# Early maxima rows, early value loads and 75 extra identity matmuls in a hybrid attention kernel on eight cores

## The chip, the cores and the metric

One Trainium2 chip, eight cores, one launch. The batch has 2 sequences of 2048 tokens; core `4b+o` owns chunk `o` (512 tokens) of sequence `b` and computes the first two layers for the whole sequence itself, its own chunk first, so no core waits for another. The metric is the device time of the slowest core in microseconds.

## The reference, cut to what matters

```python
x = x + attn_a(layernorm(x))   # 16 heads of 16; each token sees 44 offsets: 0..40, 96, 128, 384; softmax; gain; w_out
x = x + ffn(layernorm(x))      # 8 weight groups, one per chunk, linear: W2 (W1 x + b1) + b2
x = x + attn_b(layernorm(x))   # full attention over all 2048 tokens of a sequence, rope, 16 heads
x = x + ffn(layernorm(x))
# x: (2, 2048, 256) float32
```

## The kernel before

It has two stages with a barrier of all engines between them.

**Local stage** (`local_stage`). Four chunks, 0 to 3. For each: layer norm, projections q, k, v; `products` (24 slots of elementwise q times shifted k, done in part by VectorE, L1145, and in part by GpSimd, L712, and summed by TensorE, L811); `scores`, then eight units of `logits`, `soft`, `weights` (softmax over the 44 offsets); `skew_out`/`skew_in` (each unit's band goes through DRAM and comes back sheared, L646, L651); `turn` (transposes, L909), `pv` (weights by values, L922), `y` (output projection, L822), then the tail: `add`, norm, `t_turn`, `ffn`, `update`, norm, `t_turn`, `qk`, `values`, `rotate`, `rest`, `last` (the keys are stored, L1014), `store_values` (L669). Each engine walks a list written out by hand (`SP_ORDER`, `POOL_ORDER`, `PE_ORDER`, `ACT_ORDER`, `DVE_ORDER`); an entry `3:ffn.1` is chunk 3, step ffn, part 1. Semaphores keep them correct in any order; an engine that reaches a step whose input isn't there waits, with all that is behind it.

**Work ahead.** The full attention wants, for each query, the largest score. A unit of that is one float16 matmul of 48 rows by 512 keys (L390) and a maximum over the 512 columns (L1218 in the local stage, L1677 in the next). 84 of the 256 units are done in the local stage as `3:ahead.0` to `3:ahead.41`, two in each. They need keys and queries loaded back from DRAM: `load_keys.0` loads the keys of chunks 0 and 1 and then all queries (L399), since the query tile `qs` also holds the constant `sj` that the products use; `load_keys.1` loads the keys of chunk 2.

**Full attention** (`full_attention`). Four rounds y over groups of heads, each over 16 key tiles kt: two score matmul pairs (L1520), exp on ScalarE (L1656), eight weigh matmuls in two parts (L1538), and the remaining 172 units of maxima in between. Scores carry the negative maximum as two extra rows of `qs`; making these is `max_rows(r)`: three small VectorE steps (L357 to L360), a transpose (L1490), a copy (L1695) and two small DMAs (L1443). `max_rows(0)` uses the maxima over chunks 0 to 2, which are known when the stage begins; nothing of round 0 can start before its rows have landed. The keys of chunk 3 are loaded at the start of the stage, six DMAs of L380, and TensorE waits for them at kt = 2 (`KEYS_FROM`). The values come in four loads (L1436), the first ahead of the keys on the queue, three behind the rows.

Of the kernel before, what the change touches and what calls it, by code (L numbers as in the profile page):

```python
# [106 lines left out]
VW = HD + 1  # L107

# [7 lines left out]
    1:load_v96.1 1:skew_in.3 0:load_angles.0 1:skew_out.4 2:load_v96.0 1:skew_out.5 1:skew_in.4-5 1:skew_out.6-7
    1:skew_in.6-7 1:load_tail.0 2:skew_out.0-1 2:load_v64.0 2:skew_in.0-1 1:load_angles.0 2:skew_out.2-3 2:load_v96.1
    2:skew_in.2-3 2:load_v64.1 2:skew_out.4-5 2:skew_in.4 3:load_v96.0 2:skew_in.5 2:skew_out.6 2:load_tail.0 2:skew_out.7
    2:skew_in.6 3:load_v64.0 2:skew_in.7 0:store_values.0 3:skew_out.0-1 3:load_v96.1 3:skew_in.0-1 3:skew_out.2-3
    1:store_values.0 2:load_angles.0 3:skew_in.2-3 3:load_keys.0 3:skew_out.4-5 3:load_v64.1 3:skew_in.4-5 3:load_keys.1  # L120
# [12 lines left out]
    0:products.3 0:fold_out.0 0:products.4 0:k.1 0:products.5-7 0:q.1 0:fold.4 0:products.8-11 0:fold.5 0:logits.0 0:fold.6
    0:products.12-13 1:h_turn.0 0:products.14-15 1:h_turn.1 0:logits.1 0:fold.7 0:fold_out.1 0:products.16-17 1:k.0
    0:products.18 0:logits.2 0:products.19 0:fold.8-9 0:products.20 1:q.0 0:logits.3 0:products.21-23 0:turn.0 0:logits.4
    0:fold.10 1:products.0 0:pv.0 1:products.1-2 0:turn.1 0:fold.11 0:pv.1 1:v.0 0:logits.5 1:products.3 1:v.1 1:products.4
    0:fold_out.2 0:turn.2 1:products.5 0:pv.2 1:products.6-7 1:k.1 0:turn.3 1:q.1 0:logits.6 1:products.8-11 0:pv.3
    0:logits.7 0:fold.12-14 1:products.12 0:turn.4 1:products.13 1:logits.0 2:h_turn.0 0:pv.4 1:products.14-15 0:turn.5
    0:fold.15 0:fold_out.3 2:h_turn.1 1:logits.1 1:products.16 0:pv.5 2:k.0 1:products.17-18 0:turn.6 1:products.19
    1:logits.2 0:pv.6 1:products.20 0:turn.7 2:q.0 1:products.21 0:pv.7 2:v.0 1:logits.3 1:products.22-23 0:y.0-1 1:turn.0  # L140
    2:products.0 1:logits.4 1:pv.0 2:products.1 2:v.1 2:products.2 2:k.1 2:products.3 1:turn.1 1:logits.5 2:q.1 2:products.4
    1:pv.1 0:t_turn.0 2:products.5-6 1:turn.2 0:ffn.0-1 1:pv.2 2:products.7 1:turn.3 1:logits.6 2:products.8-9 1:pv.3
    2:products.10-11 1:logits.7 3:h_turn.0 0:t_turn.1 1:turn.4 2:products.12 0:qk.0 2:logits.0 1:pv.4 3:h_turn.1 1:turn.5
    2:products.13-15 0:qk.1 2:logits.1 1:pv.5 2:products.16-17 3:k.0 1:turn.6 2:products.18 1:pv.6 3:q.0 2:logits.2 1:turn.7
    2:products.19 1:pv.7 0:values.0-1 2:products.20-21 2:logits.3 2:products.22 1:y.0 2:products.23 2:turn.0 2:logits.4 1:y.1
    2:pv.0 3:v.0 3:products.0-1 2:turn.1 2:logits.5 3:v.1 2:pv.1 1:t_turn.0 3:products.2-3 1:ffn.0-1 2:turn.2 2:pv.2
    2:logits.6 3:products.4 2:turn.3 3:k.1 2:pv.3 3:products.5-6 2:logits.7 1:t_turn.1 3:products.7 1:qk.1 3:q.1
# [1717 lines left out]
```

## Time and profile before

| | us |
|---|---|
| median of 3 runs | 661.7 (659.34 to 664.07) |
| the profiled execution's own time | 656.62 |
| its span, first to last instruction, slowest core | 654.8 |
| spans of the eight cores | 645.8 to 654.8 |
| TensorE busy / VectorE / ScalarE / GpSimd | 552.3 / 457.1 / 340.9 / 297.7 |
| mean granted TensorE clock, core 1 | 0.914 |

A granted clock of 1.00 is 2.4 GHz and 0.50 is 1.2 GHz. Busy shares are averages over stages whose limits differ: GpSimd's 297.7 us lie nearly all before 340 us, and ScalarE is busiest after 470 us. So the views are read by stage.

### The profile page before, as it was taken

The page shows a single profiled execution, that of the slowest core. Times are in us where ns is not written, and L with a number is a line of the kernel's source. Part 1 is how long each engine was busy: PE and PEld are TensorE (multiplying, and loading weights), DVE is VectorE, ACT ScalarE, POOL GpSimd, SP SyncE. Part 2 cuts the span into 40 slices and gives each one's busy share as a digit, 9 for nine tenths or more (in the row PEclk, how much of TensorE's full clock was granted, in tenths as well). Part 3 has the DMA queues.
Part 4 walks back from the last instruction along what each step waited for, and adds up shares of the span by engine and source line. Part 5 has one row for each costly group of instructions (what it writes and reads, how often), then busy time and mean ns, then how long its engine had stood idle before and what let it go on. Part 6 is the DMA issues. An engine that isn't in the chain of part 4 may idle for free. (4 is left out here: it accounts for less than half of the span.)

```text
span 654.8 us, 12739 instructions; the slowest of 8 cores (645.8 to 654.8 us)
## 1 busy us (share of the span) xinstructions
PE 552.3 (84%) x4647; PEld 264.6 (40%) x4647; DVE 457.1 (70%) x921; ACT 340.9 (52%) x949; POOL 297.7 (45%) x357
## 2 busy tenths in 40 slices
PE   1799799999989989898868898582698999999994
PEld 0463435464545446435445344350122222222453
DVE  2089968897888879696845866666485997991213
ACT  3312445555668556567464211311478668779842
POOL 7069979999988999689931120101000000000001
PEclk9999899999999999899888555776599999999997
DMA  8950189778745777668799860004520000000000
GB/s 269 261 154 1 38 221 236 205 192 175 198 128 151 202 195 179 158 156 216 210 178 214 173 175 2 1 2 120 135 75 5 2 1 2 1 1 3 1 1 33
DMA packets 48377, 76.39 MB, mean 117 GB/s; under 512 B 6064, under 2 KB 36024, under 8 KB 48312
## 3 DMA queue, kind: packets, MB, share of 16 engines
q1 hardware_dynamic: 42556, 71.56, 43.9%
q10 hardware_dynamic: 5760, 4.03, 2.0%
q8 instruction: 37, 0.61, 0.4%
q14 instruction: 24, 0.20, 0.1%
HBM read 42.89 MB, written 24.25 MB: 103 GB/s over the span
## 5 line engine op out<-in xcount | busy, mean ns | idle before, releaser
L712 POOL TENSOR_TENSOR ks<-ks,kT 128x512 f32<-128x512 f32 x168 | 202.2, 1236 | 41.7 <-ACT ks L1062 26.1
L1656 ACT ACTIVATE c_pr<-ps_s 128x1024 f32<-128x1024 f32 x128 | 127.1, 1031 | 50.8 <-PE ps_s L1520 49.3
L1145 DVE TENSOR_TENSOR ks<-PSa,kT 128x512 f32<-128x512 f32 x184 | 114.8, 678 | 3.9 <-PE PSa L811 3.8
L1677 DVE TENSOR_REDUCE mx<-ps_m 128x1 f32<-128x512 f32 x172 | 104.3, 678 | 17.7 <-PE ps_m L390 17.7
L811 PE MATMUL PSa<-ks,qs 128*32 128x512 f32 x704 | 100.3, 617 | 13.6 <-DVE ks L1145 6.9
L1478 POOL TENSOR_TENSOR x_own<-x_own,c_bc 128x512 f32<-128x512 f32 x2 | 2.5, 1268 | 188.7 <-ACT c_xn L322 188.7
L1538 PE MATMUL ps_o<-c_pr,c_vg 128*32 128x256 f32 x1024 | 83.1, 398 | 1.3 <-ACT c_ou L1635 1.0
L1218 DVE TENSOR_REDUCE mx<-PSa 128x1 f32<-128x512 f32 x84 | 52.2, 682 | 17.8 <-PE PSa L390 17.8
L1086 ACT ACTIVATE PSa<-PSa,red 128x44 f32<-128x44 f32 x192 | 52.6, 283 | 20.0 <-DVE red L1273 20.0
L1520 PE MATMUL ps_s<-qs,ks 50*128 50x512 f16 x256 | 52.0, 402 | 7.9 <-DMA qs<-nmt 7.9
L1093 ACT COPY a<-PSa 128x512 f32<-128x512 f32 x64 | 34.6, 591 | 37.2 <-PE PSa L909 37.2
L390 PE MATMUL ps_m<-ks,qs 48*128 48x512 f16 x172 | 47.5, 401 | 4.9 <-DVE mx L1677 4.9
L390 PE MATMUL PSa<-ks,qs 48*128 48x512 f16 x84 | 31.3, 531 | 19.8 <-DVE mx L1218 19.8
L1086 ACT ACTIVATION_READ_ACCUMULATOR PSa<-PSa,red 128x1 f32 x192 | 42.2, 220 | 0.0
L811 PEld LDWEIGHTS PSa<-ks,qs 128*32 128x32 f32 x704 | 18.8, 111 | 55.3 <-issue 25.7
L909 PEld LDWEIGHTS PSa<-ident,own 128*128 128x128 f32 x256 | 30.0, 148 | 19.2 <-issue 18.0
L909 PE MATMUL PSa<-ident,own 128*128 128x128 f32 x256 | 37.0, 291 | 0.6 <-ACT oT L1098 0.5
L1520 PEld LDWEIGHTS ps_s<-qs,ks 50*128 50x128 f16 x256 | 12.4, 93 | 60.5 <-issue 26.0
L1538 PEld LDWEIGHTS ps_o<-c_pr,c_vg 128*32 128x32 f32 x1024 | 20.6, 109 | 35.8 <-issue 28.6
L725 POOL TENSOR_TENSOR far<-far_w,vr 128x128 f32<-128x128 f32 x32 | 14.2, 444 | 43.9 <-PE PSa L925 42.3
L728 POOL TENSOR_TENSOR far<-far,fart 128x128 f32<-128x128 f32 x64 | 29.8, 465 | 5.0
L816 PE MATMUL PSa<-h_xm,wqkv 128*128 128x512 f32 x64 | 31.4, 613 | 0.1
(180 smaller groups left out, 833.3 us busy)
## 6 DMA issues: line engine op xcount, KB each, us to landing
skew<-band SPq DMA_DIRECT2D x64, 256.0 KB, 4.7
own<-skew SPq DMA_DIRECT2D x64, 256.0 KB, 4.7
tail_room<-in_W SPq DMA_DIRECT2D x16, 256.0 KB, 6.9
tail_room<-in_W2T SPq DMA_DIRECT2D x16, 256.0 KB, 7.7
tail_room<-vr SPq DMA_DIRECT2D x12, 256.0 KB, 5.1
vb_d<-vb SPq DMA_DIRECT2D x4, 544.0 KB, 7.5
c_vg<-vb_d SPq DMA_DIRECT2D x4, 544.0 KB, 7.6
ks<-in_x_tok SPq DMA_DIRECT2D x4, 512.0 KB, 4.5
```

The costliest lines, as they stand in the source:

```text
L390: return pe.matmul(dst, A["qs"][rows, x, pair, tile * P:(tile + 1) * P], A["ks"][rows, x, pair, chunk * CH:(chunk + 1) * CH], start=True, ...
L712: pool.tensor_tensor(prod_p[:, n % RING, :], qT[:, c, :], kT[:, c, col:col + CH], ALU.mult).then_inc(prod_p_ready, 1)
L811: pe.matmul(PS[SLOT * g:SLOT * (g + 1), SC_BANK, :], sj[:, BANK_J * bank + 4 * g + r, :], rhs[:, n % RING, :], start=(r == 0), stop=(r == ...
L909: tr = pe.transpose(PS[:, TURN_BANK[half], h * P:(h + 1) * P], own[:, w % 2, 4 * half + h, :], ident[:, :])
L1086: ex = act.activation(bank[:, h, :], logits[:, h, :], ACT.Exp, bias=red[:, w % 2, 0, h:h + 1], accum_out=red[:, w % 2, 1, h:h + 1])
L1093: act.copy(a0[:, 4 * half:4 * half + 4, :], PS[:, TURN_BANK[half], :].rearrange("p (h t) -> p h t", h=4)).then_inc(turn_sb, 1)
L1145: dve.tensor_tensor(prod_d[:, n % RING, :], PS[:, Q_BANK[c], :], kT[:, c, col:col + CH], ALU.mult).then_inc(prod_d_ready, 1)
L1218: dve.tensor_reduce(A["mx"][:, x, t, m, chunk:chunk + 1], PS[:, AHEAD_BANKS[u % len(AHEAD_BANKS)], :], AX_X, ALU.max).then_inc(ahead_read, 1)
L1520: pe.matmul(s_pair(n)[:, t, :], ks[rows, y, pair, kt * P:(kt + 1) * P], qs[rows, x, pair, :], start=True, stop=True).then_inc(s_ps, 1)
L1538: mm = pe.matmul(ps_o[SLOT * j:SLOT * (j + 1), cols], vg[:, first:first + SLOT], pr[:, kt % PR_RING, j, cols], start=(part == 0 and (kt == ...
L1656: act.activation(pr[:, kt % PR_RING, 2 * pair:2 * pair + 2, :], s_pair(n), ACT.Exp, scale=exp_scale).then_inc(p_ready, 1)
L1677: dve.tensor_reduce(mx[:, x, t, m, chunk:chunk + 1], m_bank(slot), AX_X, ALU.max).then_inc(m_read, 1)
```

## The change

1. `max_rows(0)` leaves the full attention. A new step `3:known.0` does its work in the local stage: VectorE forms the rows once the 48 units of the first head group over chunks 0 to 2 are done, TensorE transposes them in one of the banks of the work ahead, and SP, as the very last entry of its list, sends them to `qs` slot 0. TensorE waits for these (`known_ld`) before its first scores.
2. The values of chunks 0 to 2 are loaded in the local stage (`3:load_values.0-2`); only chunk 3's is loaded after the barrier, behind the six key loads, which now come first. For this the value tile `vg` is shared by both stages; `sc`, `a0`, `hmask`, `pbias` and small tiles of the local stage lie inside it. The SBUF copy `lg` of the logits is gone: the masked logits of the first tile of a group stay in PSUM.
3. `sj` has memory of its own, so that the queries can be loaded early: a step `3:load_queries.0` with a semaphore of its own, ahead of `2:skew_out.4`.
4. `warm.0` to `warm.20`: 75 float16 matmuls of the identity (128x128, 512 columns), results unused, among the last steps of chunk 3, in groups of 2 to 4, with 11 after `y.1`, 11 after `ffn.1` and 12 at the very end.
5. All five order lists are new.

```diff
-    0:skew_out.4-5 ... 3:skew_in.6-7 3:load_tail.0 3:load_angles.0 2:store_values.0 3:store_values.0
+    3:load_queries.0 2:skew_out.4-5 2:skew_in.4-5 3:load_v96.0 2:skew_out.6-7 2:skew_in.6 0:store_values.0 3:load_v64.0
...
+    3:load_keys.1 3:skew_out.6-7 3:skew_in.6-7 3:load_tail.0 2:store_values.0 3:load_angles.0 3:load_values.0-2
+    3:store_values.0 3:known.0
 PE_ORDER = """
-    -1:turn.0-1 0:h_turn.0-1 -1:k.0-1 -1:v.0-1 0:k.0 0:fold.0-1 0:norm.0 0:q.0 0:v.0 0:fold.2-3 0:products.0-2 0:v.1
+    -1:turn.0 -1:turn.1 0:h_turn.0 0:h_turn.1 -1:k.0 -1:k.1 -1:v.0 -1:v.1 0:k.0 0:q.0 0:v.0 0:fold.0 0:v.1 0:products.0
...
+    3:ahead.9 3:logits.7 3:ahead.10 3:turn.4 3:ahead.11 3:ahead.12 3:ahead.13 3:ahead.14 3:ahead.15 3:warm.0 3:pv.4
+    3:ahead.16 3:ahead.17 3:warm.1 3:turn.5 3:ahead.18 3:ahead.19 3:warm.2 3:pv.5 3:ahead.20 3:ahead.21 3:warm.3 3:ahead.22
+    3:warm.4 3:ahead.23 3:warm.5 3:y.0 3:warm.6 3:known.0 3:ahead.24 3:turn.6 3:ahead.25 3:warm.7 3:pv.6 3:ahead.26 3:turn.7
+    3:ahead.27 3:ahead.28 3:warm.8 3:pv.7 3:ahead.29 3:y.1 3:warm.9 3:ahead.30 3:ahead.31 3:warm.10 3:t_turn.0 3:warm.11
+    3:ahead.32 3:ahead.33 3:warm.12 3:ffn.0 3:warm.13 3:ahead.34 3:ffn.1 3:warm.14 3:ahead.35 3:ahead.36 3:warm.15 3:t_turn.1
+    3:warm.16 3:ahead.37 3:values.0 3:warm.17 3:ahead.38 3:qk.1 3:warm.18 3:ahead.39 3:values.1 3:warm.19 3:ahead.40
+    3:ahead.41 3:warm.20
 ACT_ORDER = """
-    3:turn.7 3:pv.7 3:t_guess.0 3:t_norm.0 3:t_take.0 3:t_guess.1 3:t_norm.1 3:t_take.1 3:rotate.2-3 3:values.0 3:last.2-3
-    3:values.1
+    3:pv.6 3:turn.7 3:pv.7 3:t_guess.0 3:t_norm.0 3:t_take.0 3:t_guess.1 3:t_norm.1 3:t_take.1 3:rotate.2 3:values.0-1
+    3:rotate.3 3:last.2-3
+WARM = (2, 2, 2, 2, 2, 2, 4, 2, 2, 2, 11, 2, 2, 3, 3, 11, 2, 2, 3, 2, 12)
...
+                elif what == "warm":
+                    pe.wait_ge(far_weighed, NG * UNITS)
+                    if i >= WARM_MOVED:
+                        pe.wait_ge(turn_sb, 2 * NG * UNITS)
+                    bank = L_BANK if i < WARM_MOVED else TURN_BANK[0]
+                    for _ in range(WARM[i]):
+                        pe.matmul(PS[:, bank, :], identb[:, :], identb[:, :].unsqueeze(1).broadcast_to([P, TILES, P]), start=True, stop=True)
+                elif what == "known":
+                    need(pe, ahead_read, KNOWN_AT - len(AHEAD_BANKS) + 1)
+                    pe.wait_ge(known_step, NM_STEPS)
+                    pe.transpose(ahead_bank(KNOWN_AT)[:, 0:P // 2].bitcast(F16), ...).then_inc(ahead_ps, 1)
...
+                elif what == "known":                      # SP
+                    sp.wait_ge(ahead_read, KNOWN_AT + 1)
+                    sp.wait_ge(A["query_ld"], QUERY_LOADS)
+                    load_max_rows(sp, A, 0, A["known_ld"])
...
-    ROUNDS = [(0, 0, NG - 1), (0, HG, NG)] + [(x, x, NG) for x in range(1, ITERS)]
+    ROUNDS = [(0, HG)] + [(x, x) for x in range(1, ITERS)]
...
-            load_values(0)
             load_keys(sp, I, D, A, NG - 1, NG, A["last_ld"])
+            load_values(sp, D, A, NG - 1)
+            sp.dma_start(ident[:, :], I["ident"]).then_inc(ident_ld, 16)
             max_rows(0)
-            for g in range(1, NG):
-                load_values(g)
-            sp.dma_start(ident[:, :], I["ident"]).then_inc(ident_ld, 16)
-            max_rows(1)
...
-            max_rows(0)
-            pe.wait_ge(neg_ld, NEG)
+            pe.wait_ge(A["known_ld"], NEG)
```

## Rows read from the trace of the kernel before

**Rows 1.** The cores view: span and mean granted clock of one core.
```profile
core 1: 654.8 us, clock 0.914
```

**Rows 2.** Windows by stage, core 1: stretch, length, busy time by engine, clock, DMA share.
```profile
38.00:120.00 82.00, 74.36 (x497) 36.20 (x499) 69.97 (x122) 31.42 (x134) 76.34 (x77) 0.98 0.53 135
...
330.00:358.00 28.00, 21.00 (x161) 13.96 (x156) 13.34 (x33) 13.88 (x55) 8.04 (x16) 0.82 1.01 187
358.00:403.00 45.00, 38.80 (x298) 17.44 (x297) 33.92 (x59) 11.77 (x46) 6.28 (x15) 0.59 0.57 139
403.00:453.00 50.00, 31.44 (x104) 18.24 (x102) 34.02 (x85) 11.28 (x27) 2.63 (x4) 0.74 0.07 22
...
504.00:655.00 151.00, 135.22 (x1248) 50.68 (x1248) 91.90 (x167) 101.04 (x112) 2.49 (x2) 0.98 0.01 5
```

**Rows 3.** Waits of GpSimd, 38 to 330 us: total, times, longest.
```profile
POOL ks L712 <- ACT ks L1062: 26.1, 2, 25.6
```

**Rows 4.** Timeline of TensorE near the start: start, length, line, operation.
```profile
32.10 3.62 PE L761 MATMUL PSa<-tail_room 128*128 128x256 f32 x16
...
35.69 1.96 PE L816 MATMUL PSa<-h_xm,wqkv 128*128 128x512 f32 x4
```

**Rows 5.** Timeline of SP's queue between 330 and 360 us.
```profile
336.10 5.22 SPq L399 DMA_DIRECT2D qs<-q_d  x6
...
356.33 3.33 SPq L651 DMA_DIRECT2D own<-skew  x4
```

**Rows 6.** Windows of 1.5 us around 390 us, same columns as rows 2.
```profile
388.00:389.50 1.50, 1.50 (x5) 0.86 (x3) 0.00 (x0) 0.00 (x0) 0.00 (x1) 0.50 0.82 186
...
391.00:392.50 1.50, 0.99 (x3) 0.28 (x3) 1.50 (x4) 0.00 (x0) 0.00 (x0) 1.00 0.96 346
...
394.00:395.50 1.50, 1.25 (x8) 0.24 (x7) 1.33 (x4) 0.41 (x1) 0.00 (x0) 0.50 0.00 0
```

**Rows 7.** Timeline of TensorE, 385 to 444 us; brackets: idle before, and releaser.
```profile
385.98 3.78 PE L822 MATMUL PSa<-wo,oT 128*128 128x256 f32 x8
...
403.25 3.78 PE L822 MATMUL PSa<-wo,oT 128*128 128x256 f32 x8
...
412.00 0.61 PE L390 MATMUL PSa<-ks,qs 48*128 48x512 f16 x1 [4.24 <-DVE mx L1218]
...
441.41 1.99 PE L822 MATMUL PSa<-wqkv_b,t_xm 128*128 128x256 f32 x8
```

**Rows 8.** Timeline of VectorE: one of the small steps of the rows, twice.
```profile
453.11 0.99 DVE L359 TENSOR_SCALAR nmp<-nm 128x16 f16<-128x16 f32 x1
...
482.63 0.17 DVE L359 TENSOR_SCALAR nmp<-nm 128x16 f16<-128x16 f32 x1
```

**Rows 9.** Timeline of ScalarE at the local stage's end.
```profile
448.47 0.59 ACT L1126 COPY vb<-PSa 128x512 f32<-128x512 f32 x1 [2.29 <-DVE rot_room L1183]
```

**Rows 10.** Waits of SP's queue, 380 to 520 us.
```profile
SPq L412 <- DMA vb_d<-vb: 2.3, 1, 2.3
```

**Rows 11.** Chain that ended last, at the stage boundary: start, length, what.
```profile
452.83 0.37 SPq L1436
...
457.76 5.67 DMA qs<-nmt
463.48 0.61 PE ps_s L1520 x2
...
467.18 0.58 PE ps_s L1520 x2
```

**Rows 12.** Instructions on tile ks, 450 to 475 us: the six key loads.
```profile
L380 SPq DMA_DIRECT2D ks<-k_d x6: 577/583/584, 453.2 to 456.4; - x6
...
DMA to landing us min/median/max: 5.4/5.9/7.8
```

**Rows 13.** Windows of 1.5 us in round 0, same columns as rows 2.
```profile
473.50:475.00 1.50, 1.50 (x11) 0.20 (x8) 0.75 (x2) 1.02 (x1) 0.00 (x0) 0.50 0.00 0
...
478.00:479.50 1.50, 1.50 (x20) 0.43 (x19) 1.26 (x3) 1.36 (x2) 0.00 (x0) 1.00 0.00 0
```

More of the change, by code:

```diff
@@ L116 @@
[L116 to L120, printed above, removed]
@@ L133 @@
[L133 to L137, printed above, removed]
@@ L138 @@
[L138 to L147, printed above, removed]
@@ L153 @@
-    3:turn.6 3:ahead.21-22 3:pv.6 3:ahead.23 3:turn.7 3:ahead.24-25 3:pv.7 3:ahead.26 3:y.1 3:ahead.27-28 3:t_turn.0
-    3:ahead.29 3:ffn.0-1 3:ahead.30-32 3:t_turn.1 3:ahead.33-34 3:values.0 3:ahead.35-36 3:qk.1 3:ahead.37-38 3:values.1
-    3:ahead.39-41
+    -1:turn.0 -1:turn.1 0:h_turn.0 0:h_turn.1 -1:k.0 -1:k.1 -1:v.0 -1:v.1 0:k.0 0:q.0 0:v.0 0:fold.0 0:v.1 0:products.0
+    0:products.1 0:k.1 0:norm.0 0:fold.1 0:products.2 0:products.3 0:fold.2 0:products.4 0:products.5 0:fold.3 0:products.6
@@ L172 @@
-    2:t_norm.0 2:t_take.0 3:turn.1 3:scores.5 3:soft.4 2:t_guess.1 3:pv.1 2:t_norm.1 2:t_take.1 3:soft.5 3:turn.2 3:pv.2
-    2:rotate.2-3 2:last.2-3 3:soft.6 3:turn.3 3:pv.3 3:soft.7 3:turn.4 3:pv.4 3:turn.5 2:values.0-1 3:pv.5 3:turn.6 3:pv.6
-    3:turn.7 3:pv.7 3:t_guess.0 3:t_norm.0 3:t_take.0 3:t_guess.1 3:t_norm.1 3:t_take.1 3:rotate.2-3 3:values.0 3:last.2-3
-    3:values.1
+    -1:guess.0 -1:normalise.0 -1:take.0-1 0:h_guess.0 0:h_norm.0 0:h_take.0-1 -1:k.0-1 0:norm.0 -1:v.0-1 0:k.0 0:q.0 0:v.0-1
@@ new lines @@
+    2:k.1 1:soft.4 1:pv.0 1:turn.1 1:pv.1 2:scores.0 0:t_guess.0 1:soft.5 2:q.1 1:turn.2 1:pv.2 3:h_guess.0 0:t_norm.0
+    0:t_take.0 1:soft.6 3:h_norm.0 1:turn.3 1:pv.3 0:t_guess.1 1:turn.4 2:scores.1 1:soft.7 1:pv.4 2:scores.2 0:t_norm.1
+    3:h_take.0 0:t_take.1 3:h_take.1 2:soft.0 1:turn.5 0:rotate.0 0:last.0 3:k.0 2:soft.1 1:pv.5 0:rotate.1 2:scores.3
+    1:turn.6 1:pv.6 0:rotate.2 0:last.1-2 1:turn.7 2:soft.2 0:values.0 1:pv.7 2:scores.4 0:values.1 3:q.0 2:soft.3 2:turn.0
+    0:rotate.3 0:last.3 2:pv.0 2:scores.5 2:turn.1 1:t_guess.0 3:v.0 2:soft.4 1:t_norm.0 2:soft.5 2:pv.1 1:t_take.0 3:v.1
@@ new lines @@
+    3:scores.0 2:turn.2 3:k.1 2:pv.2 2:turn.3 2:soft.6-7 2:pv.3 2:turn.4 3:scores.1 2:pv.4 3:q.1 1:t_guess.1 2:turn.5
+    1:t_norm.1 2:pv.5 3:scores.2 1:t_take.1 3:soft.0 2:turn.6 1:rotate.2 3:soft.1 2:pv.6 2:turn.7 1:values.0 1:last.2
+    1:values.1 2:pv.7 1:rotate.3 3:scores.3 3:soft.2 1:last.3 2:t_guess.0 3:turn.0 2:t_norm.0 2:t_take.0 3:soft.3 3:scores.4
+    3:pv.0 3:turn.1 2:t_guess.1 3:scores.5 2:t_norm.1 2:t_take.1 3:soft.4 3:pv.1 3:turn.2 2:rotate.2 3:soft.5 2:rotate.3
+    2:last.2 2:values.0 2:last.3 3:pv.2 3:soft.6 3:turn.3 3:pv.3 3:soft.7 2:values.1 3:turn.4 3:pv.4 3:turn.5 3:pv.5 3:turn.6
@@ L196 @@
-    3:ahead.3-4 3:soft.7 3:ahead.5-8 3:weights.7 3:ahead.9-26 3:add.0 3:t_stats.0 3:t_rs.0 3:ahead.27-29 3:update.0
-    3:t_stats.1 3:ahead.30 3:t_rs.1 3:ahead.31-36 3:rotate.2 3:ahead.37-38 3:rotate.3 3:rest.2 3:ahead.39 3:rest.3
-    3:ahead.40-41
+    -1:stats.0 0:h_stats.0 -1:rs.0 0:h_rs.0 0:fold.0-1 0:products.0-2 0:fold.2-3 0:products.3-4 0:norm.0 1:h_stats.0
+    0:products.5-9 0:fold_out.0 0:fold.4 0:products.10-11 1:h_rs.0 0:fold.5-6 0:products.12 0:soft.0 0:products.13-14
+    0:weights.0 0:products.15 0:soft.1 0:fold.7 0:products.16 0:weights.1 0:products.17-20 0:fold_out.1 0:fold.8 0:soft.2
@@ L199 @@
+    3:soft.7 3:ahead.10-12 3:weights.7 3:ahead.13-23 3:known.0 3:ahead.24-29 3:add.0 3:t_stats.0 3:t_rs.0 3:ahead.30-34
+    3:update.0 3:t_stats.1 3:t_rs.1 3:ahead.35-38 3:rotate.2 3:ahead.39 3:rotate.3 3:rest.2-3 3:ahead.40-41
 """
@@ L1697, in max_rows @@
                 if r == 0:
-                    dve.tensor_tensor(known[:, :, :], high, low, ALU.add).then_inc(known_sb, 1)
-                elif r == 1:
                     dve.tensor_tensor(fall[:, :, :], high, low, ALU.add).then_inc(fall_step, 1)
```

232 lines of the change are left out of this document (135 added, 97 removed).

## Prediction

> **What bounds the kernel now.** I read the cores view first. The slowest core spans 654.8 us at a mean clock of 0.914 [rows 1], so TensorE ran below 2.4 GHz somewhere. The windows by stage say where, and what limits each stage [rows 2]. From 38 us on GpSimd is the busiest engine, 76.34 of 82 us: the products bound the local stage, and GpSimd's one long wait is at its start, 25.6 us until the first projected q reaches it [rows 3]. From 330 us GpSimd has almost nothing left. There the DMA engines are full (share 1.01), and the last units of chunk 3 go through DRAM and back. From 358 to 403 us TensorE is busy 38.8 of 45 us, but at a clock of 0.59. From 403 to 453 us nothing is full (TensorE 31.44, VectorE 34.02 of 50 us, clock 0.74): a serial chain of chunk 3's tail. From 504 us the clock is 0.98, TensorE busy 135.22 of 151 us. The chain of waits at the stage boundary shows the emptiest stretch: the barrier opens at 452.83, the maxima rows are 5.67 us under way from 457.76, and the first scores start at 463.48 [rows 11]. Those 10.65 us hold no work on TensorE but one transpose.
>
> The profiled execution took 656.62 us, of which 654.8 us are span; it is 5.1 us under the median of 661.7 us. I work out a difference in this execution and set it against the median.
>
> **1. The stage boundary, -6.8 us.** `max_rows(0)` and its two DMAs go. TensorE may now start round 0 at the barrier, but at kt = 2 it waits for chunk 3's keys, which can't be loaded earlier. So what counts is when kt = 2 starts: before, at 467.18, 14.3 us after the barrier [rows 11]. After, six key loads are first on the queue. They were issued from 453.2 to 456.4, 0.64 us apart, so the sixth goes out 3.2 us after the barrier. Its landing took 5.4 to 7.8 us [rows 12], with three value loads and the rows beside it; now only one value load is. Upper bound: 3.2 + 7.8 = 11.0 us. Lower bound: 3.2 us of issue and the 2.3 us that a store of values needed at the end with little beside it [rows 10], 5.5 us. I take 7.5 us, between the lower bound and the 8.6 us of the fastest landing seen. 14.3 - 7.5 = 6.8 us, range 3.3 to 8.8 us. Round 0 isn't bound by VectorE at its start, so this stays gained.
>
> The rows themselves now go out last in SP's list. Behind them nothing is queued but the barrier's own wait, and kt = 0 and 1 have the time until the keys land to absorb a late row. So known_ld is late only if it lands over 4 us after the barrier. Cost nothing; without that cover up to 3 us.
>
> **2. The end of the local stage, -1.5 us.** Before, ScalarE copied the second values at 448.47, behind the four stores of the keys [rows 9]; only then could `store_values` go, and SP waited 2.3 us for it [rows 10]. The new list copies both values before `rotate.3`, so the keys' stores come last. They are issued where the copy stood, and the copy (0.59) and its store's issue and part of its landing leave the path. Bounds: 0 and 0.59 + 2.3 = 2.9 us; I take the middle.
>
> **3. The new steps, 0.** `known` adds five small VectorE steps. One such took 0.17 us and, beside GpSimd's copy, 0.99 us [rows 8]: 0.9 to 5.0 us. It stands in the work ahead, where VectorE has 11 us free in 45 [rows 2]. Without that cover it costs its 0.9 us. The three early value loads go out when DMA is at 0.07 [rows 2] and wait only for stores long landed; behind them on SP stand only the last store and the rows. Dropping `lg` moves an operand from SBUF to PSUM in 8 of 32 units. I take 0, 0.5 us either way.
>
> **4. Queries loaded early, -3.5 us.** Before, six query loads held SP's queue for 5.22 us from 336.10, in front of `skew_out.4`, and their bytes shared full DMA engines with the band; the band of unit 4 was fetched only at 356.33 [rows 5]. This chain ends in `turn.7` and `y.1`. The loads move to where chunk 2 is in work and GpSimd is the bound. Upper bound 5.22 us of issue; lower bound 0, if TensorE's own list is what holds `turn.7` (below). I take two thirds.
>
> **5. Queue for the first q, -1.5 us.** TensorE did 3.62 us of fold matmuls at 32.10 before `q.0` at 35.69 [rows 4], and GpSimd waited for q [rows 3]. The new list puts `q.0` first. But ScalarE now does `norm.0` before copying the v of the chunk ahead, which delays k. Bounds 0 and 3.62; I take under half. Later orders of this GpSimd-bound stretch I take at 0: it is busy 93% there, so they can hardly gain more than the rest, 5.7 us in each 82.
>
> **6. The 75 matmuls, -5 us.** First what the trace shows of the clock. It was 0.50 up to 389.5, although TensorE was fully busy, then 1.00 after the 3.78 us of full 128x128 float32 matmuls of `y.0`, and 0.50 again at 394 [rows 6, 7]. In between ran only the 48-row matmuls of the work ahead, which wait for VectorE. So full-array work raised the clock, and thin work with gaps lost it. The identity matmuls are full-array work. In price, eight instructions of L822 took 3.78 us at 1.2 GHz and 1.99 at 2.4 GHz [rows 7]: 0.47 and 0.25 us each, my price for one warm matmul.
>
> The Trainium skill (TensorE: Matmul & The Clock Gate, Back-to-back issue gap) gives 512 columns 427 ns cold and 216 ns warm. By that the whole set would cost 32 or 16 us of TensorE, where mine says 35 or 19.
>
> Of the 75, 20 lie before `pv.7`, among steps that were bound by TensorE. 39 lie where it stands: 13 and 14 around the two waits for the norm (one was 4.24 us [rows 7]) and 12 at the end. 16 lie between steps of the tail. On the path: 36. If the clock stays at 2.4 GHz: the stretch from `warm.0` (about 381 us) to 403 held 22 us of work at about 0.57; at full clock that is 12.5 us, plus 20 x 0.25 = 5, so -4.5 us. In the tail `y.1` and `values.0` fall from 3.78 to 1.99 each, ffn and the two transposes by some 2.5 us together, -6.1, plus 16 x 0.25 = 4, so -2.1. Together -6.6; VectorE still has room (33.92 of 45, 34.02 of 50 [rows 2]). I expect the clock up for about three quarters of it: -5 us.
>
> Sum: -6.8 - 1.5 - 3.5 - 1.5 - 5 = -18.3 us. 661.7 - 18.3 = 643.4, predicted 643 us, own range 636 to 650. Chance 0.50.
>
> **The rivals.**
> *The clock stays at 1.2 GHz* (chance 0.11). The warm matmuls come two at a time between thin ones, and `turn` and `pv` among them did not raise the clock before. Then 36 x 0.47 = 16.9 us are added on the path; the 12 at the end take 5.6 us against 3.9 us without TensorE before the barrier, 1.7 more. -13.3 + 18.6 = +5.3: 667 us, and over 668.3 if the queries' gain fails too. It decides from 28 cold matmuls on the path on (13.3 / 0.47). For it: 367 to 389 us, fully busy and slow. Against it: every full-array group of 3.8 us was followed by a rise.
> *The clock stays up into round 0* (0.14). Round 0 ran 11 matmuls in 1.5 us at 0.50 and 20 at 1.00 [rows 13]; from 467.2 to 475.5 that is 8.3 us for 4.6, -3.7. With the full -6.6 and queries at 5.2: -25.3, 636 us, 632 if the boundary gives its 8.8 and more. Against it: TensorE is still empty for 4 us at kt = 2.
> *Only the boundary pays* (0.16). The warm matmuls cost what they gain, the queries and the start are hidden behind TensorE's and GpSimd's lists: -8.3, 653 us.
> *The new orders starve GpSimd* (0.07). It waited some 20 us in 290; as much again undoes everything: 662 to 665 us.
> *A third clock level* (0.02). Were all eight cores' extra matmuls to bring a lower clock in the full attention, its 135.22 us of TensorE would grow: a clock of 0.9 gives +15 us, 658, one of 0.81 +32, 675. Against it: 0.98 with eight cores busy [rows 2]. The Trainium skill (TensorE: Matmul & The Clock Gate, What's actually happening) warns of a 13/16 clock when three or more cores of a die run dense matmuls; by that rule the 0.98 couldn't stand, so here the trace disagrees.
>
> **How the numbers follow.** About 1% (6.6 us) is what a measurement of this kernel can tell from no change. Faster by more, under 655.1: the forecast, the high clock, most of the third case: 0.77. Within 1%: 0.13. Slower by more: 0.10, from the cold case without its gains, the orders at their worst and the third level. The range leaves out the lower third of the high clock and everything above the boundary case with its low bound: 632 to 657.
>
> **What would show it.** The barrier near 437 to 445 us; the first L1520 within 2 us behind it, kt = 2 some 7.5 us behind it, waiting for DMA ks; granted clock above 0.85 from 385 to 450 us; `pv.7` before 396 us; no L399 near 336 us; round 0's first windows at 0.50. Wrong it would be if the clock stays near 0.6 there, if GpSimd's last product ends later than the 325 us of before, or if kt = 2 starts later than 11 us behind the barrier.

## The result: 692.8 us, slower by 4.8%

The changed kernel took 692.81 us (median of four, 689.26 to 697.75), the kernel before 662.88 in the same comparison: ratio 1.048, 95% interval 1.038 to 1.057. The forecast was 643, its range ended at 657. In some executions part of the cores were granted a clock of 0.81 of 2.4 GHz for long stretches and took longer, so beside the median of the slowest core I give the mean span of the cores whose own mean clock was 0.915 or more ("clear cores"), with their number.

The cores view of the profiled execution, span and mean granted clock:

```profile
core 0: 682.0 us, clock 0.903
core 1: 695.9 us, clock 0.889
core 2: 677.8 us, clock 0.940
core 3: 677.1 us, clock 0.934
core 4: 686.7 us, clock 0.908
core 5: 682.4 us, clock 0.905
core 6: 681.1 us, clock 0.932
core 7: 680.3 us, clock 0.932
```

Every core is slower, 682.9 us in the mean against 651.8 before. Windows by stage on core 1, the columns and mostly the stretches of [rows 2], and one more from 120 to 280 us:

```profile
38.00:120.00 82.00, 75.28 (x472) 36.52 (x471) 63.68 (x117) 25.90 (x112) 66.62 (x68) 0.96 0.59 124
120.00:280.00 160.00, 136.24 (x1221) 70.84 (x1220) 117.32 (x245) 81.09 (x343) 125.39 (x151) 0.90 0.65 155
330.00:358.00 28.00, 26.90 (x202) 15.19 (x199) 19.59 (x37) 14.86 (x65) 23.97 (x29) 0.81 0.80 203
358.00:403.00 45.00, 35.46 (x264) 19.99 (x261) 24.98 (x62) 21.48 (x84) 17.67 (x23) 0.74 0.73 133
403.00:453.00 50.00, 44.73 (x342) 19.62 (x341) 39.02 (x71) 11.01 (x44) 6.28 (x15) 0.72 0.63 152
453.00:501.00 48.00, 36.84 (x144) 18.78 (x142) 28.75 (x76) 10.93 (x26) 2.49 (x2) 0.84 0.10 33
544.00:695.00 151.00, 136.57 (x1274) 50.65 (x1270) 91.98 (x167) 103.21 (x114) 2.53 (x2) 0.98 0.01 5
```

The kernel before had this in the added stretch, same core:

```profile
120.00:280.00 160.00, 147.13 (x1503) 80.93 (x1499) 134.06 (x283) 96.53 (x400) 143.55 (x174) 0.99 0.70 176
```

The full attention at the end is as it was (136.57 of 151 us at 0.98). The loss stands in the local stage, where GpSimd sets the pace: 66.62 of 82 us where it had 76.34 [rows 2], then 125.39 of 160 where it had 143.55. No other engine took its place: from 120 to 280 us TensorE, VectorE and ScalarE all do less too, TensorE 1221 matmuls for 1503. Core 1 had a mean clock of only 0.90 there, but core 2, at 0.97, shows the same, 128.36 us of GpSimd for 143.43. From 330 to 358 us, where GpSimd had little left before (8.04 us [rows 2]), it is still busy 23.97 of 28 us. Its waits from 38 to 330 us on this core say on what:

```profile
POOL ks L761 <- PE PSa L862: 26.0, 20, 5.1
POOL far L774 <- issue: 19.3, 10, 5.2
POOL far L774 <- PE PSa L988: 8.3, 2, 5.1
POOL ks L761 <- POOL far L777: 3.0, 16, 0.3
```

Before, the start was the one long wait [rows 3], no wait at `far` was over 1 us, and the sums of TensorE (L811) held GpSimd up less often:

```profile
POOL ks L712 <- PE PSa L811: 12.1, 9, 4.5
```

The trace gives the start of each of GpSimd's 168 products, numbered from 0, 42 to a chunk; the mean over the eight cores says where time was lost. The two last columns are the start of VectorE's first maximum of the work ahead, and the barrier (GpSimd's first memset behind it):

```
product number              0     20     60    100    140    160    167   maximum  barrier
before                   39.2   63.4  127.3  197.2  276.6  315.4  326.1     359.1    451.0
after                    38.1   62.8  137.8  220.1  311.3  347.7  361.5     391.0    489.4
e1, old lists            40.6   64.6  128.5  198.6  278.4  317.1  327.9     360.7    455.3
e4, new lists, no warm   37.4   62.5  137.5  218.7  306.1  341.6  354.8     383.8    474.3
```

After is 0.6 us ahead at product 20, 10.5 behind at 60, 22.9 at 100, 34.7 at 140 and 35.4 at the last. From the barrier to the end the mean core takes 193.5 us, 7 less than the 200.8 of before.

The second part of the loss is in the tail. TensorE on core 2, the columns of [rows 7]; L922 are the identity matmuls:

```profile
433.45 1.99 PE L873 MATMUL PSa<-wo,oT 128*128 128x256 f32 x8
...
440.42 0.39 PE L402 MATMUL PSa<-ks,qs 48*128 48x512 f16 x1 [4.01 <-DVE mx L1282]
440.73 4.23 PE L922 MATMUL PSa<-identb 128*128 128x512 f16 x11
444.81 0.38 PE L349 MATMUL PSa<-ident,tail_room 128*128 128x128 f32 x2
...
457.82 0.60 PE L402 MATMUL PSa<-ks,qs 48*128 48x512 f16 x1 [3.72 <-DVE mx L1282]
458.36 3.97 PE L922 MATMUL PSa<-identb 128*128 128x512 f16 x11
462.16 1.04 PE L349 MATMUL PSa<-ident,tail_room 128*128 128x128 f32 x8
...
477.00 0.39 PE L402 MATMUL PSa<-ks,qs 48*128 48x512 f16 x1 [2.86 <-DVE mx L1282]
477.32 4.35 PE L922 MATMUL PSa<-identb 128*128 128x512 f16 x12
482.12 0.39 PE L1576 MATMUL ps_s<-qs,ks 50*128 50x512 f16 x2 [0.45 <-PEq L439]
...
490.39 0.61 PE L1576 MATMUL ps_s<-qs,ks 50*128 50x512 f16 x2 [5.23 <-DMA ks<-k_d]
```

`y.1` takes 1.99 us where it took 3.78 on this core. This is not the matmuls' doing: before, it took 1.99 on five of the eight cores already, and in e4, which has none of the 75 matmuls, it takes 1.99 on all eight. The matmuls did raise the clock: 0.81 to 0.93 on the cores from 423 to 488 us, where the same part of e4 (408 to 473 us) has 0.71 to 0.74. But the large groups run behind the wait, not in it. In TensorE's list `ahead.31` stands before `warm.10`. It needs a bank that VectorE frees only when the norm's work is done, so TensorE stands for 4.01 us, and when the turn's input is there too (ScalarE has written it by 440.97 us), 11 identity matmuls come first.

### The profile page after: what moved, and what is told of

Same layout as the page of the kernel before. It is cut to its first block and busy times, and to the rows that moved or that the text cites. A ratio compares the mean times of both kernels' runs of the same rounds, so it can differ in the third digit from the quotient of the medians.

```text
span 695.9 us, 12897 instructions; the slowest of 8 cores (677.1 to 695.9 us)
## 1 busy us (share of the span) xinstructions
PE 590.6 (85%) x4722; PEld 278.2 (40%) x4722; DVE 450.2 (65%) x921; ACT 338.8 (49%) x949; POOL 295.5 (42%) x357
## 5 line engine op out<-in xcount | busy, mean ns | idle before, releaser
L1208 DVE TENSOR_TENSOR ks<-PSa,kT 128x512 f32<-128x512 f32 x184 | 114.7, 679 | 12.8 <-PE PSa L862 12.7
L862 PE MATMUL PSa<-ks,sj 128*32 128x512 f32 x704 | 107.2, 661 | 13.3 <-DVE ks L1208 8.0
L1149 ACT ACTIVATE PSa<-PSa,vg 128x44 f32<-128x44 f32 x256 | 70.3, 284 | 46.3 <-DVE vg L1343 46.1
L1594 PE MATMUL ps_o<-c_pr,vg 128*32 128x256 f32 x1024 | 82.3, 395 | 1.3 <-ACT c_ou L1690 1.0
L1156 ACT COPY vg<-PSa 128x512 f32<-128x512 f32 x64 | 34.8, 599 | 51.0 <-PE PSa L972 50.8
L1149 ACT ACTIVATION_READ_ACCUMULATOR PSa<-PSa,vg 128x1 f32 x256 | 56.6, 221 | 0.0
L1576 PE MATMUL ps_s<-qs,ks 50*128 50x512 f16 x256 | 50.5, 391 | 6.6 <-DMA ks<-k_d 5.6
L774 POOL TENSOR_TENSOR far<-vg,vr 128x128 f32<-128x128 f32 x32 | 13.2, 413 | 80.3 <-PE PSa L988 60.3
L402 PE MATMUL PSa<-ks,qs 48*128 48x512 f16 x84 | 28.3, 479 | 18.4 <-DVE mx L1282 16.2
L862 PEld LDWEIGHTS PSa<-ks,sj 128*32 128x32 f32 x704 | 19.0, 113 | 56.8 <-issue 27.7
L1142 ACT ACTIVATE vg<-PSa,vg 128x512 f32<-128x512 f32 (+1 forms) x24 | 16.6, 694 | 44.9 <-PE PSa L862 44.9
L1576 PEld LDWEIGHTS ps_s<-qs,ks 50*128 50x128 f16 x256 | 12.3, 93 | 58.7 <-issue 27.4
L1594 PEld LDWEIGHTS ps_o<-c_pr,vg 128*32 128x32 f32 x1024 | 20.5, 108 | 35.6 <-issue 28.4
```

What stands on the lines that cost most here:

```text
L402: return pe.matmul(dst, A["qs"][rows, x, pair, tile * P:(tile + 1) * P], A["ks"][rows, x, pair, chunk * CH:(chunk + 1) * CH], start=True, ...
L862: pe.matmul(PS[SLOT * g:SLOT * (g + 1), SC_BANK, :], sj[:, BANK_J * bank + 4 * g + r, :], rhs[:, n % RING, :], start=(r == 0), stop=(r == ...
L1149: ex = act.activation(bank[:, h, :], logits[:, h, :], ACT.Exp, bias=red[:, w % 2, 0, h:h + 1], accum_out=red[:, w % 2, 1, h:h + 1])
L1156: act.copy(a0[:, 4 * half:4 * half + 4, :], PS[:, TURN_BANK[half], :].rearrange("p (h t) -> p h t", h=4)).then_inc(turn_sb, 1)
L1208: dve.tensor_tensor(prod_d[:, n % RING, :], PS[:, Q_BANK[c], :], kT[:, c, col:col + CH], ALU.mult).then_inc(prod_d_ready, 1)
L1576: pe.matmul(s_pair(n)[:, t, :], ks[rows, y, pair, kt * P:(kt + 1) * P], qs[rows, x, pair, :], start=True, stop=True).then_inc(s_ps, 1)
```

## The experiments

The groups ran on different chips, and in three of the five many cores had the clock of 0.81, so a run is compared with the kernel before of its own group, or by clear cores. By these the kernel before has 652.0 us (134 spans, first and fourth group), 652.9 (5, second), 651.5 (25, third) and 650.4 (68, fifth). For the kernel after, the profiled execution has 679.1 us (4), all four together 679.6 (22), their cores at 0.935 and above 677.6 (11). With the identity matmuls a core's mean clock is higher, so there the bound also lets in cores with a short stretch at 0.81.

### First group: lists and matmuls apart

**e1, old lists.** The changed kernel with the five old lists, the three kinds of new steps put in by hand, no identity matmuls:

```diff
 SP   ... 3:load_keys.0 +3:load_queries.0 ... 2:store_values.0 +3:load_values.0-2 3:store_values.0 +3:known.0
 PE   ... 3:ahead.23 +3:known.0 3:turn.7 ...
 DVE  ... 3:ahead.23 +3:known.0 3:ahead.24 ...
```

> The changed kernel with the five order lists of before; of the new steps it has known, load_queries (right behind load_keys.0) and load_values, but no warm matmuls. Theory O (the new orders alone starve GpSimd): the last product of GpSimd is back near 325 us, and only the stage boundary and the end of the local stage pay: 648 to 656 us. Theory M (the new places in memory, with the logits kept in PSUM, slow the local stage): still near 690 us.

656.22 us, 0.988 of before (0.982 to 0.994); clear cores 649.8 us (27).

**e2, new lists alone.** The kernel before with the five new lists without the new kinds of steps, queries and values loaded where they were.

> The kernel before with the five new order lists, without the steps known, warm, load_queries and load_values. Theory O: GpSimd's last product near 375 us, and without the boundary's gain the time is above that of the changed kernel: 695 to 710 us. Theory M: near 662 us.

687.35 us, 1.031 (1.022 to 1.040); clear cores 675.0 (9). Less than expected, and slower than the kernel before by much more than can be doubted.

**e3, old lists with the 75 matmuls**, at the places between the same neighbours.

> e1_old_orders with the 75 warm matmuls put at the corresponding steps of the old TensorE list. If they raise the clock as the prediction had it, 3 to 7 us under e1_old_orders and a granted clock above 0.85 from 385 to 450 us; if they stay at 1.2 GHz, up to 15 us above it.

660.95 us, 0.996 (0.993 to 1.000); clear cores 654.4 (76).

**e4, new lists without them:** the kernel after with

```diff
-WARM = (2, 2, 2, 2, 2, 2, 4, 2, 2, 2, 11, 2, 2, 3, 3, 11, 2, 2, 3, 2, 12)
+WARM = (0,) * 21
```

> The changed kernel with every warm group empty (the waits of the steps stay). If the warm matmuls pay in this order, 3 to 7 us above the changed kernel's 692.8; if they cost, below it. The clock from 440 to 500 us, 0.84 to 0.95 with them, falls to 0.6 to 0.75 if they are what holds it up.

676.76 us, 1.019 (1.013 to 1.025); clear cores 666.3 (26).

So the lists lose and the matmuls lose, both ways round: new lists cost 16.5 us on clear cores (649.8 to 666.3), the matmuls 4.6 among the old and 12.8 among the new (666.3 to 679.1). The data part of the change is worth 2.2 us. From `y.1` to the barrier the mean core takes 47.7 us in e1 and 53.3 in e3, 41.3 in e4 and 48.5 in the kernel after: the new tail by itself is shorter, and in both tails most of what the matmuls cost falls here. `y.1` in e4, core 2, without any of them:

```profile
431.66 1.99 PE L892 MATMUL PSa<-wo,oT 128*128 128x256 f32 x8
```

In e1 the boundary gives all 7, so some is lost ahead of it. TensorE in e1, core 2, where the hand-made list puts `known` before `turn.7`:

```profile
401.70 0.61 PE L419 MATMUL PSa<-ks,qs 48*128 48x512 f16 x2
404.43 0.27 PE L943 MATMUL PSa<-identb,nmp 128*128 128x128 f16 x1 [2.12 <-DVE nmp L389]
404.56 1.94 PE L989 MATMUL PSa<-ident,own 128*128 128x128 f32 x8
```

and the same place in the kernel before:

```profile
398.30 0.61 PE L390 MATMUL PSa<-ks,qs 48*128 48x512 f16 x2
398.85 1.96 PE L909 MATMUL PSa<-ident,own 128*128 128x128 f32 x8
```

On each of the eight cores TensorE stood 2.12 to 2.15 us for VectorE's small steps. In the kernel after, and in e4, there is no such wait: `warm.6` or other steps stand between. GpSimd is a little late in e1 too: 1.3 us at the first product, 1.8 at the last (327.9 against 326.1).

### Second group: which list, which chunk

**e5, far one product later.** The kernel after without matmuls; on GpSimd each `far` stands one product step later:

```diff
-0:products.20 0:far.0 0:far.1 0:products.21 ... 1:products.1 0:far.2 1:products.2 ...
+0:products.20 0:products.21 0:far.0 0:far.1 ... 1:products.2 0:far.2 1:products.3 ...
```

> The kernel after without its 75 matmuls (676.8 us before), with one edit: on GpSimd's list each far step stands one product step later; the other four lists are as before. Theory A (GpSimd stands at the far steps for a product of TensorE that isn't there yet, about 16 us of waits put down to issue and 56 to TensorE, and this is what the new lists lose): 662 to 669 us. Theory B (the loss is spread over all five lists, each wait of GpSimd only shows where TensorE and VectorE are behind): the waits at far shrink and others at the product ring grow, 674 to 679 us.

700.35 us where the kernel before took 678.49; four clear cores, 669.4. Not better than e4's 666.3: moving `far` one step later gives nothing back, so GpSimd's waits at `far` show the lateness rather than cause it. Theory A falls.

**e6, old lists and new tail**, turned at `3:ahead.0` on TensorE, `3:soft.6` on ScalarE and VectorE, `3:products.23` on GpSimd, `2:store_values.0` on SyncE; **e7, turned at the last chunk's first product.**

> The changed kernel with no identity matmuls; every list is the old one up to where the last chunk's softmax ends (GpSimd's last product, TensorE's first ahead step), and the new one behind it. Old lists throughout gave 656.2 us, new lists throughout 676.8, and from the last product with the values to the barrier the first took about 55 us and the second 42. Theory A (the new tail is shorter by itself, as values stand ahead of the last turn of the queries): 646 to 652 us. Theory B (the new tail only looks short because all else had long been done when it began): 655 to 658 us.

> As the kernel with the new tail only, but the lists turn from old to new at the first product step of the last chunk; chunks 0 to 2 keep the old lists. Theory A (the new lists lose a little in every chunk, about 5 us each as the trace's milestones drift): 4 to 8 us over the kernel with the new tail only, so 650 to 659 us. Theory B (they lose it all in one place late in the stage): 666 us and more. Theory C (all of it in the first three chunks): within 2 us of the kernel with the new tail only.

671.24 and 681.38 us; of both only two clear cores, 645.6 and 652.3 us. So e7 is 6.7 us above e6, within the 4 to 8 of its Theory A: the new lists lose in the last chunk too. Two cores each is thin, and Theories A and C lie close, but C's 2 us it is not.

**e8, SyncE's old list among the new ones.**

> The kernel after without its 75 matmuls (676.8 us), with the old list on SyncE alone (queries' load behind the first keys, values' behind the last chunk but one's store, the known maxima last), the four engines' lists new. Theory A (the engines' orders carry the loss, the loads come in time in either list): 673 to 679 us. Theory B (SyncE's new list makes loads or the skewed copies late and everything behind them): 667 us or less.

709.97 us, but its four clear cores span 666.4, as e4's. Putting SyncE's old list back cures nothing, Theory A; the median shows the clock. From 40 to 200 us every core of this run's profile was granted about 0.8.

### Third group: the groups of matmuls

**e9, e4 once more** on this chip:

> The kernel after without its 75 matmuls once more, as the anchor of this group: on the first chip it took 1.019 of the time of the kernel before, and the second group's runs fell on a chip that granted TensorE 0.81 for long stretches. If its ratio is again 1.014 to 1.025, the ratios of the groups can be compared; if it is 1.03 or more with stretches of 0.81 in chunks 0 to 2, the new lists lose more on such a chip, and the two runs of the second group on new lists (1.032 and 1.046) show the chip, not their edits.

702.0 us where before took 670.86; clear cores 665.7 (11), where the first group had 666.3. The new lists' loss on clear cores is the same on both. What the clock adds, in windows of core 4 and then of core 3 of this profile:

```profile
240.00:360.00 120.00, 110.63 (x970) 60.07 (x968) 79.00 (x167) 59.15 (x240) 88.43 (x109) 0.79 0.79 169
...
240.00:360.00 120.00, 105.50 (x1035) 57.72 (x1034) 90.71 (x185) 65.42 (x267) 101.47 (x121) 0.97 0.78 187
```

TensorE is busier at 0.79 and issues 970 matmuls for 1035; GpSimd, which waits for it, does 109 steps for 121 (the two cores own different chunks, so a part of this may be theirs). Core 4 spans 680.0 us, core 3 667.5.

**e10, the groups of 11, 11 and 12 emptied; e11, all 75, but these three ahead of the `ahead` that waits:**

```diff
-3:warm.9 3:ahead.30 3:ahead.31 3:warm.10 3:t_turn.0
+3:warm.9 3:warm.10 3:ahead.30 3:ahead.31 3:t_turn.0
-3:warm.14 3:ahead.35 3:ahead.36 3:warm.15 3:t_turn.1
+3:warm.14 3:warm.15 3:ahead.35 3:ahead.36 3:t_turn.1
-3:warm.19 3:ahead.40 3:ahead.41 3:warm.20
+3:warm.19 3:warm.20 3:ahead.40 3:ahead.41
```

> The kernel after with its three largest groups of identity matmuls (11, 11 and 12) emptied, 41 are left. Theory A (these three stand in TensorE's list behind an ahead step that waits for VectorE, run only when the wait is over and put 4.2 + 4.0 + 4.4 = 12.6 us on the path, against some 4 us that the faster clock gives): 8 to 13 us less than the kernel after, 1.029 to 1.036 of before, and 3 to 8 us more than the kernel with none. Theory B (the cost of the 75 is the throttle's: more work, lower clock elsewhere): it falls with their number, so 34 of 75 give back 45% of 16 us, 7 us.

> The kernel after with all 75 identity matmuls, but the three largest groups stand ahead of the ahead steps that wait for VectorE (group 10 before ahead 30, group 15 before ahead 35, group 20 before ahead 40). Theory A (they then run inside the wait, and the turns and ffn behind them run at the higher clock): 10 to 16 us less than the kernel after, at or up to 4 us under the one without the three groups, and in the trace they end before the next turn's wait is over. Theory B (the cost is the throttle's): within 3 us of the kernel after.

e10: 697.26 us, clear cores 670.3 (18), those at 0.935 and above 665.9 (6); against none (e9, 665.7) the 41 that are left cost between 0 and 4.6 us. e11: 681.58 us, 1.013 (1.004 to 1.022), clear cores 667.1 (25), those at 0.935 and above 664.3 (15). Against the 679.1 of the kernel after, moving three names in TensorE's list took away 12 us, taking the three groups out 9. Theory A. TensorE in e11, core 2:

```profile
457.47 2.97 PE L941 MATMUL PSa<-identb 128*128 128x512 f16 x13
...
462.61 0.39 PE L421 MATMUL PSa<-ks,qs 48*128 48x512 f16 x1 [1.64 <-DVE mx L1301]
462.92 1.09 PE L368 MATMUL PSa<-ident,tail_room 128*128 128x128 f32 x8
```

13 matmuls now run at 2.4 GHz inside the wait, of which 1.64 us are left, and the turn follows at once. Against the new lists with no matmuls (665.7) that is 1.4 us more by the first bound, 1.4 less by the second: the gain is 2 us at most. From `y.1` to the barrier e11 takes 40.1 us, where e9 takes 41.1 and e10 42.9.

**e12, new lists up to the last chunk, old ones then.**

> The kernel after without its 75 matmuls, new lists for chunks 0 to 2 and, from the last chunk's first product step on, the old ones; the counterpart of the kernel that had old lists first and new ones last. If the new lists' loss lies in chunks 0 to 2 it takes as long as with new lists throughout (within 4 us); if it lies in the last chunk's lists, it comes within 5 us of the old ones throughout (0.988 of before); if it is spread, halfway.

690.41 us, clear cores 672.3 (12): 7 us above new lists throughout, which none of the three cases foresaw. Where two sets of lists meet, something is lost that neither loses whole; most likely the steps in flight don't fit, which e14 shows for its own seam.

### Fourth group

**e13, queries' load early** in e1: `3:load_queries.0` moved to just before `2:skew_out.4`.

> The kernel with the old lists, the known maxima and the values prepared, no identity matmuls (0.988 of before; its undisturbed cores span 650 us against 654 of before), with one step moved on SyncE: the load of the queries stands where the change puts it, ahead of the fifth skewed copy of chunk 2, and not behind the last chunk's first keys. Theory A (term 4 of the forecast: this frees SyncE's queue for the last chunk's band): 2 to 4 us less, spans 646 to 648, 0.982 to 0.986 of before. Theory B (TensorE's own list sets when the last turn runs): within 1 us, 0.987 to 0.989.

657.0 us, 0.996 (0.991 to 1.001); clear cores 650.0 (68), e1 had 649.8. SyncE's queue, core 2 of e1 and then of e13:

```profile
340.98 6.04 SPq L428 DMA_DIRECT2D qs<-q_d  x6
347.12 6.07 SPq L712 DMA_DIRECT2D skew<-band  x4
...
363.23 1.77 SPq L717 DMA_DIRECT2D own<-skew  x3
```
```profile
267.64 4.58 SPq L428 DMA_DIRECT2D qs<-q_d  x6
...
340.01 5.72 SPq L717 DMA_DIRECT2D own<-skew  x4
...
351.16 6.88 SPq L712 DMA_DIRECT2D skew<-band  x4
...
364.74 1.77 SPq L717 DMA_DIRECT2D own<-skew  x2
```

The load is gone from in front of `3:skew_out.4` (347.12 and 351.16 us), but the queue gets there no sooner. The fetches of units 2 and 3 (at 340.01 in e13) come later: 332.9 and 336.1 us in the mean of the cores, 329.3 and 330.9 in e1. So the band of unit 4 is fetched at 359.3 us, in e1 at 359.8, and `turn.7` starts at 403.2 us, in e1 at 401.9. By the time this is Theory B, but its reason, TensorE's list, was not tested: the band never came early.

**e14, old lists to the fifth product of chunk 1, then new; e15, new to its 21st product, then old; e16, SyncE's new list with four old ones.**

> No identity matmuls; old lists up to the fifth product step of chunk 1, the new ones from there to the end. By GpSimd's milestones the new lists lose 9 us between the products 20 and 60 of the stage (of 168), 11 between 60 and 100, 10 between 100 and 140 and gain 4 behind; the cut is near product 29. Theory A (the loss is spread over chunks 0 to 2): undisturbed cores span 662 to 667 us, as against 650 with old lists throughout and 667 with new ones. Theory B (a wrong start in chunk 0, which the lists carry on): 655 us or less.

> No identity matmuls; new lists up to the 21st product step of chunk 1 (about product 45 of 168), the old ones from there. Theory A (spread): about 8 to 10 of the 17 us are lost, undisturbed cores span 657 to 661 us. Theory B (all of it in chunk 0 and its hand over to chunk 1): 665 us and more. Theory C (all behind): 652 us or less.

> No identity matmuls; the four engines' old lists with SyncE's new one, the counterpart of the kernel with the old SyncE list among new ones. Theory A (SyncE's list follows the engines' lists and is worth nothing by itself): undisturbed cores span 650 to 656 us, 0.988 to 0.997 of before. Theory B (SyncE's new order is the part of the new lists that pays, as loads and copies come earlier): 646 us or less.

689.85 us, 1.043 (1.033 to 1.054), clear cores 679.4 (24); 673.25 us, 1.026 (1.014 to 1.038), clear cores 664.4 (26); 684.14 us, clear cores 667.5 (12). A product step holds 1.75 of GpSimd's 168 products on average, so these cuts lie near products 49 and 77, not 29 and 45 as the expectations have it. That of e14 also gives the losses of the new lists from product 20 to 60, 100 and 140 as 9, 11 and 10 us and 4 gained behind; by the table above they are 11, 11 and 8, and 3 gained. e14 is slower than new lists throughout and so is no answer to where: against e1 it lost 21 us between products 54 and 60, just behind its seam, nearly all in one wait of GpSimd (core 2):

```profile
139.12 1.27 POOL L778 TENSOR_TENSOR ks<-ks,kT 128x512 f32<-128x512 f32 x1 [17.39 <-PE PSa L879]
```

e15 was 2.1 us ahead of e1 at product 42, 5.0 behind at 46, 14.4 at its seam (77), and from there, on old lists, kept the pace of e1 (13.7 behind at 160): by the starts of the products the new lists lose where they are in force, from chunk 0's end on, and not behind. e16 missed both theories: SyncE's new list among four old ones costs 18 us, as much as all five new ones do. VectorE's waits from 40 to 330 us on core 3 of e16:

```profile
DVE tail_room L1403 <- DMA q_d<-rot_room: 8.8, 1, 8.8
...
DVE h_parts L309 <- DMA ks<-in_x_tok: 5.7, 1, 5.7
DVE x_own L1269 <- DMA bcc<-bc_d: 4.9, 1, 4.9
```

Loads and stores that SyncE issues in the order that suits the new lists come late for the old ones.

### Fifth group: what beats both

**e17** is e6 once more, **e18** the same with all 75 matmuls placed as in e11.

> The kernel with old lists to the end of the last chunk's softmax and new ones behind, once more: on its first chip nearly all cores had long stretches of a granted clock of 0.81, and only 2 of 48 core spans were undisturbed (645.6 us). Theory A (the new tail is worth some 4 us, as values stand ahead of the last turn of queries): undisturbed cores span 645 to 648 us, 0.980 to 0.985 of before. Theory B (no gain beyond the old lists with known maxima and values): 649 to 652 us, 0.986 to 0.990.

> The same with all 75 identity matmuls, the three large groups ahead of the ahead steps that wait for VectorE, as in the run where this took 10 us and more off of the kernel after. Theory A (well placed, the 75 pay in a tail that isn't late): 2 to 5 us under the kernel with none, undisturbed cores span 641 to 646 us. Theory B (they only pay back what they cost, as in the new lists): within 2 us of it. Theory C (as in the old lists with the groups behind the waits, 4 us more): 649 us and more.

e17: 667.42 us where before took 671.25, 0.994 (0.986 to 1.002), clear cores 644.9 (34) against 650.4 of before in this group. e18: 664.80 us, 0.989 (0.981 to 0.997), clear cores 648.4 (24), 646.4 at 0.935 and above (14). The new tail is worth 3.3 us more than e1 was over its own before (5.5 against 2.2); 2.1 of that would be TensorE's wait at `known`, which in this tail is covered: the transpose comes without a wait on all eight cores. Whether the matmuls gain in e18 isn't settled, clear cores say no and the medians a little; from `y.1` to the barrier e18 takes 39.3 us and e17 41.0, so well placed they give back some 2 us there, but the spans of the clear cores don't show them. e1 and e18 beat both kernels: the kernel before by about 1% in the medians, by 2 us (0.3%) on clear cores. On clear cores e17 is the best, by 5.5 us (0.8%), though the interval of its medians includes 1.

## Why the prediction was wrong

The sum on clear cores, from 652.0 us: e1 to 649.8 (-2.2), the new tail -3.3, new lists ahead of the tail, in chunks 0 to 2 and the last chunk's products, +20 (from 5.5 below before to 14.3 above; the difference of two runs, not a run of its own), the 75 matmuls as placed +12.8 (together 679.1), and +3.8 as mean over all cores of the profiled execution, four of which ran a stretch at 0.81. 682.9 us is the mean of its spans.

- **Term 1, the stage boundary, -6.8: right.** From barrier to end 7 us less. On core 2, kt = 2 starts 8.46 us behind the barrier (490.39 and 481.93), where 7.5 was forecast and it had been 14.3 [rows 11].
- **Term 2, end of the local stage, -1.5: right in sign and size,** -1.2 us once the wait at `known` is taken out of the 3.3. That the early copy of the values is what gives it was not tested alone.
- **Term 3, new steps at 0: right in the kernel after, but it hangs on the place.** The cover named was VectorE's free time. What matters is TensorE's list: with `known` right behind the maxima that it needs, TensorE stands 2.1 us.
- **Term 4, queries early, -3.5: wrong, 0** (e13). I had the right lower bound and the wrong choice. The failed step is that 5.22 us less of queue ahead of `skew_out.4` bring the band earlier: it was fetched at 359.3 us for 359.8, as the queue was as late for other reasons. Whether TensorE's list would have held an earlier band stays open.
- **Term 5: the step that failed.** The first product came 1.1 us earlier, near the 1.5. But "Later orders of this GpSimd-bound stretch I take at 0", because they "can hardly gain more than the rest", bounded the gain only. GpSimd's busy share of 93% said how little there was to win and how much there was to lose: it held only as long as four in-order lists fed it in step. The new ones lost 20 us, 11 of them between products 20 and 60. That was the rival "the new orders starve GpSimd", given 0.07 and 662 to 665 us; its mechanism came, its size was taken from GpSimd's own waits of before, 20 us, set against the full gain of all other terms, which didn't come.
- **Term 6, the matmuls, -5: wrong, +12.8.** The clock did rise, but a part of the gain counted on was there without them: `y.1`, entered as falling from 3.78 to 1.99 us, takes 1.99 in e4 and did so before on five cores, where the forecast had read core 1 alone. And "39 lie where it stands" was read from their number between two names, not from the order within the list: 34 of them stand behind an `ahead` that waits, take 4.23 + 3.97 + 4.35 = 12.55 us, and end when TensorE is already late. Taking them out gave 8.8 us of the 12.8 (e10), moving them ahead of that step 12.0 (e11). What the clock gives back is 2 us at most even then. In e4 TensorE is busy 25.1 of the 40 us ahead of the barrier (core 2) and waits the rest, which fits, but why it is so little was not tested.
- **"A third clock level", given 0.02, came in the wrong place.** It was set aside by the full attention's 0.98, which still stands. The 0.81 came in the local stage instead.
- One bound doesn't add up: the high clock's 636 us less 2.0 for a boundary of 8.8 gives 634, not 632.

The signs named ahead read as follows: barrier near 489, not 437 to 445; GpSimd's last product starts at 361.5 us (before 326.1), where "later than the 325 us of before" was given as what would refute; first L1576 0.19 us behind the barrier on core 2, as forecast; the clock above 0.85 in the tail, moved by the 38 us of lateness, came on seven cores (0.86 to 0.93) and not on core 1 (0.81).

What stays open: which steps of the new lists ahead of the tail do it. On GpSimd, TensorE and VectorE the new lists put most of the units' steps up to six product steps earlier (a few later); that this makes the engines wait for each other in turn fits the four engines' lower busy time, but no single step was shown to carry it. A `far` one step later (e5) and SyncE's old list (e8) cure nothing; yet SyncE's new list alone costs 18 us among old ones (e16), so no list can be cleared by itself. The four engines' lists were not exchanged one by one.

## What to carry to other kernels

When a change rewrites the order of in-order engines, a bound that is 93% busy is a reason to price a loss, not to write 0: each list is a promise to the others, and a part of a new schedule can cost more than the whole. Filler put "into a wait" must stand ahead of the instruction that waits; find that instruction in the engine's own list, since it is often not the consumer one has in mind. Taking a transfer out of a queue gains only if what stands behind it then goes out sooner; what else holds the queue has to be read too. And a duration read on one core can be another on its neighbours: `y.1` had two before the change.
